# An expert layer that works on all eight experts for every token, changed to work on each token's two

**Profiler page.** The page is one execution under the profiler, slowest core; times in us unless marked ns, Lnnn a source line. Parts: engine busy times, 40 slices in busy tenths (PEclk is TensorE's granted clock), DMA queues, the critical chain, the costliest instruction groups (busy, mean ns, idle before and its releaser), DMA issues.

```text
span 2140.9 us, 35201 instructions
## 1 busy us (share of the span) xinstructions
PE 1959.9 (92%) x15802; PEld 1449.4 (68%) x15802; DVE 769.4 (36%) x1975; ACT 595.4 (28%) x919; POOL 76.2 (4%) x112
## 2 busy tenths in 40 slices
PE   6989998899989999898997899999979999999988
PEld 5767777677677776677775566666646666767666
DVE  3233334323433323432343221222125546445462
ACT  1132231332323223223222212112123434333332
POOL 0000000000000000000000000000000001000010
PEclk8799999999999999989998899999978999999999
DMA  8000000000000000000002000000010000000000
GB/s 236 1 1 1 1 1 1 1 1 1 1 1 1 1 1 1 2 1 2 1 34 86 0 1 1 1 1 0 5 35 1 1 8 1 1 8 1 9 1 8
DMA packets 8297, 24.77 MB, mean 12 GB/s; under 512 B 1001, under 2 KB 6092, under 8 KB 7155
## 3 DMA queue, kind: packets, MB, share of 16 engines
q1 hardware_dynamic: 8148, 22.54, 3.4%
HBM read 20.96 MB, written 1.57 MB: 11 GB/s over the span
## 4 chain that ended last, share of the span: by engine, by line
PE 83%; DVE 12%; ACT 3%; issue 1%; DMA 0%; POOL 0%; SPq 0%; DVEq 0%; ACTq 0%; POOLq 0%
PE ps L453 71%; DVE neg L1503 5%; PE ps L683 3%; PE ps L673 3%; PE ps L570 2%; ACT ring L1043 1%; PE ps L628 1%; PE ps L484 1%; PE ps L525 1%; DVE neg L1501 1%; PE ps L860 1%; PE ps L513 1%; DVE moms L1566 1%; DVE neg L1500 1%; ACT ou L1058 1%
## 5 line engine op out<-in xcount | busy, mean ns | idle before, releaser
L1043 ACT ACTIVATE ring<-ps 128x1024 f32<-128x1024 f32 (+1 forms) x240 | 232.7, 980 | 436.6 <-PE ps L453 363.6
L1503 DVE TENSOR_REDUCE neg<-ps 128x4 f32<-128x1024 f32 x192 | 234.5, 1225 | 273.3 <-PE ps L453 273.1
L453 PE MATMUL ps<-kz,qt 32*128 32x256 f32 x1152 | 167.7, 419 | 45.0 <-DVE negp L1495 22.6
L453 PE MATMUL ps<-qt,rw 128*128 128x512 f32 (+1 forms) x512 | 192.2, 632 | 0.9 <-DVE qt L1857 0.9
L453 PEld LDWEIGHTS ps<-lw,zone 128*128 128x128 f32 x1024 | 165.6, 190 | 21.2 <-issue 21.2
L453 PE MATMUL ps<-xt,lw 97*128 97x256 f32 x672 | 172.6, 409 | 7.8 <-ACT xp L1122 4.7
L453 PE MATMUL ps<-lw,zone 128*128 128x192 f32 x1024 | 174.4, 329 | 0.0
L453 PE MATMUL ps<-qm,kz 32*128 32x256 f32 x1152 | 167.6, 421 | 4.5 <-ACT pkp L1043 2.4
L453 PEld LDWEIGHTS ps<-xt,lw 97*128 97x128 f32 x672 | 130.2, 201 | 41.1 <-ACT xt L1078 9.7
L453 PEld LDWEIGHTS ps<-kz,qt 32*128 32x128 f32 x1152 | 93.9, 194 | 83.3 <-DVE neg L1503 30.2
L1908 DVE SCALAR_TENSOR_TENSOR x<-ps,cw,x 128x192 f32<-128x192 f32 x128 | 44.5, 411 | 280.1 <-PE ps L453 280.1
(11 more groups left out here) (228 smaller groups left out, 2809.5 us busy)
## 6 DMA issues: line engine op xcount, KB each, us to landing
lw<-in_lw SPq DMA_DIRECT2D x3, 720.0 KB
rw<-in_relw SPq DMA_DIRECT2D x1, 2048.0 KB
rw<-in_moe SPq DMA_DIRECT2D x1, 2048.0 KB, 7.6
lw<-in_moe SPq DMA_DIRECT2D x1, 1920.0 KB, 13.9
rw<-in_relw SPq DMA_DIRECT2D x1, 1792.0 KB
out<-xall SPq DMA_DIRECT2D x4, 384.0 KB, 2.6
lw<-in_lwb SPq DMA_DIRECT2D x1, 1440.0 KB
fc<-in_fc SPq DMA_DIRECT2D x2, 576.0 KB
```

What stands on the lines that cost most here:

```text
L453: return pe.matmul(o, w, m, start=start, stop=stop)
L1043: act.activation(dst, src, ACT.Exp).then_inc(*q.adds("exp_done"))
L1503: ins = dve.tensor_reduce(at, ps[:, b:b + 2, :].rearrange("p j (f k) -> p j f k", f=2), AX.X, ALU.max, negate=True)
```

**Starting point.**

| | us |
|---|---|
| median of 3 runs | 2143.72 (2131.91 to 2151.96) |
| profiled execution | 2142.87 |
| its span | 2140.9 |
| TensorE busy | 1959.9 (92%) |
| weight loads busy | 1449.4 (68%) |
| VectorE busy | 769.4 (36%) |
| ScalarE busy | 595.4 (28%) |
| GpSimd busy | 76.2 (4%) |
| mean granted TensorE clock | 0.951 of full speed |

**Computes.**

```
probs = softmax(flat @ router_w.T)                  # 8 experts
topk_probs, topk_idx = top_k(probs, 2)
importance = probs.sum(axis=0)                      # over all 2048 tokens
running = 1 + (1 - 0.9) * (importance - 1) + 0.01
balanced = topk_probs / running[topk_idx]
balanced = balanced / balanced.sum(-1)
h = silu(einsum('th,eih->tei', flat, w1))           # 192 -> 512, every expert
outs = einsum('tei,ehi->teh', h, w2)                # 512 -> 192
t = t + (take(outs, topk_idx) * balanced).sum(1)    # two of the eight are used
```

**Patch.** The two experts of every token are chosen as soon as the probabilities are there: for the first 12 tiles inside `chain_a1` of the last turn, for the last 4 after it (`choose`, small VectorE operations on all tiles at once). TensorE counts, for each token and expert, how many earlier tokens chose the same expert (`ranks`: a matmul with a strict triangle, and one with ones for each earlier tile), which with an expert's base row gives the token's place (`place`). GpSimd then writes each token's normalised row to its two places in a DRAM tensor `rows_by_expert` by indirect transfers of 128 rows (`scatter`: 2 a tile, 32 in all). That tensor, of 135 tiles, is filled with zeros at the start of the kernel.

From the counts VectorE builds a table of 39 tiles of 128 rows, enough for any split of 4096 rows over eight experts: each tile's first row, and where its expert's weights lie. SyncE reads the table into registers (`value_load`), fetches each tile's rows and first weights (384 KB) into rings of four, and stores each result over the rows it came from; TensorE also reads a register to address the second weights, which stay in SBUF. At the end GpSimd gathers each token's two result rows (`gather`, 8 indirect transfers a turn), and `first_b` adds them, scaled by their shares. The loads for stage b (`loads_b`) move from the start of the kernel to behind the fourth fetch. The old expert stage (`up`, `down`, `over`, `gates`, `experts`) goes. The diff, cut to its core:

```
@@ memory
+TILES = 2 * B * NTOK // 128 + E2 - 1
+PLACES = B * NTOK // 128
+        xin = ring[:, 0:4 * D].rearrange("p (i d) -> p i d", i=4)
+        xts = ring[0:CH, 768:768 + 3 * 256].rearrange("p (i c t) -> p i c t", i=3, c=2)
+        hds = ring[:, 1536:1536 + 3 * I2].rearrange("p (i m t) -> p i m t", i=3, m=4)
+        yst = ring[:, 3072:3072 + 4 * D].rearrange("p (i d) -> p i d", i=4)
+        moe1 = rw[0:CH, 0:4 * 2 * I2].rearrange("p (i c n) -> p i c n", i=4, c=2)
+        placed_rows = nc.dram_tensor("rows_by_expert", ((PLACES * E2 + E2 - 1) * 128, D), F32, kind="Internal").ap()
@@ SyncE
+            sp.wait_ge(blank, 1)
+            for e in range(E2):
+                rows = placed_rows[e * PLACES * 128:(e + 1) * PLACES * 128, :]
+                sp.dma_start(rows.rearrange("(p n) d -> p (n d)", p=128), late[:, 0:PLACES * D]).then_inc(zeroed, 16)
...
+            sp.wait_ge(tabled, 1)
+            sp.wait_ge(scattered, 16 * 2 * ALL)
+            def place(k):
+                return sp.value_load(table[0:1, 0, k:k + 1], min_val=0, max_val=(PLACES * E2 + E2 - 2) * 128)
+            def fetch(k):
+                if k >= 4:
+                    sp.wait_ge(turned, k - 3)
+                sp.dma_start(xin[:, k % 4, :], placed_rows[bass.ds(place(k), 128), :]).then_inc(tile_in[k % 4], 16)
+                if k >= 4:
+                    sp.wait_ge(up_mm, k - 3)
+                row = sp.value_load(table[0:1, 2, k:k + 1], min_val=0, max_val=CH * (E2 - 1))
+                sp.dma_start(moe1[:, k % 4, :, :], a["moe1"][bass.ds(row, CH), :, :]).then_inc(w_in[k % 4], 16)
+            for k in range(4):
+                fetch(k)
             for dst, src in loads_b:
                 sp.dma_start(dst, src).then_inc(ld_b, 16)
+            for k in range(TILES):
+                sp.wait_ge(y_ready, k + 1)
+                sp.dma_start(placed_rows[bass.ds(place(k), 128), :], yst[:, k % 4, :]).then_inc(tile_out[k % 4], 16)
+                if k + 4 < TILES:
+                    fetch(k + 4)
@@ TensorE
+            def ranks(t0, t1, n):
+                pe.wait_ge(chosen, n)
+                o = ps[:, 7, NTOK:NTOK + (t1 - t0) * E2]
+                last = mm(o, prior[:, :], both[:, t0:t1, :].rearrange("p i e -> p (i e)"), True, False)
+                for t in range(t0, t1 - 1):
+                    last = mm(..., ones[:, :], both[:, t, :].unsqueeze(1).to_broadcast([128, t1 - t - 1, E2]), ...)
...
+            def turn(k):
+                if k >= 2:
+                    pe.wait_ge(xts_ready, k - 1)
+                pe.wait_ge(tile_in[k % 4], 16 * (k // 4 + 1))
+                for c in range(2):
+                    last = pe.transpose(ps[0:CH, k % 2, c * 128:(c + 1) * 128], xin[:, k % 4, c * CH:(c + 1) * CH],
+                                        ident[:, :])
+                last.then_inc(turned, 1)
+            def up(k):
+                pe.wait_ge(w_in[k % 4], 16 * (k // 4 + 1))
+                if k >= 2:
+                    pe.wait_ge(hds_ready, k - 1)
+                pe.wait_ge(xts_ready, k + 1)
+                for m in range(4):
+                    for c in range(2):
+                        last = mm(ps[:, 2 + k % 2, m * 128:(m + 1) * 128],
+                                  moe1[:, k % 4, c, m * 128:(m + 1) * 128], xts[:, k % 3, c, :], c == 0, c == 1)
+                last.then_inc(up_mm, 1)
+            def down(k):
+                first = pe.value_load(table[0:1, 1, k:k + 1], min_val=0, max_val=4 * D * (E2 - 1))
+                if k >= 2:
+                    pe.wait_ge(y_ready, k - 1)
+                pe.wait_ge(hds_ready, k + 1)
+                for m in range(4):
+                    last = mm(ps[:, 4 + k % 2, 0:D], hds[:, k % 3, m, :],
+                              moe2[:, bass.ds(first + m * D, D)], m == 0, m == 3)
+                last.then_inc(down_mm, 1)
+            for k in range(TILES):
+                if k + 2 < TILES:
+                    turn(k + 2)
+                if k + 1 < TILES:
+                    up(k + 1)
+                down(k)
@@ ScalarE
+            for k in range(TILES):
+                act.wait_ge(up_mm, k + 1)
+                if k >= 3:
+                    act.wait_ge(down_mm, k - 2)
+                act.activation(hds[:, k % 3, :, :]..., ps[:, 2 + k % 2, :], ACT.Silu).then_inc(hds_ready, 1)
@@ GpSimd
+            def scatter(t0, t1, n):
+                pool.wait_ge(placed, n)
+                for t in range(t0, t1):
+                    for k in range(2):
+                        pool.indirect_dma_start(placed_rows[:, :], bass.IndirectOffsetOnAxis(slot[:, k, t:t + 1], 0),
+                                                xl[:, t, 0:D], None).then_inc(scattered, 16)
+            def gather(turn):
+                if turn >= 2:
+                    pool.wait_ge(combined, IMGS * (turn - 1))
+                for im in range(IMGS):
+                    for i in (2 * im, 2 * im + 1):
+                        for k in range(2):
+                            pool.indirect_dma_start(gy[:, turn % 2, k, i, :], None, placed_rows[:, :], ...)
...
                 for im in range(IMGS):
                     rstd_b(q, 0, im)
                     rstd_groups(q)
+                    if not more:
+                        scatter(im * LATE // 2, (im + 1) * LATE // 2, 1)
...
+            scatter(LATE, ALL, 2)
+            for n, landed in enumerate(tile_out):
+                pool.wait_ge(landed, 16 * len(range(n, TILES, 4)))
+            gather(0)
@@ VectorE, first_b and the stage
+                dve.wait_ge(gathered[q.coming % 2][im], 16 * 4 * (q.coming // 2 + 1))
+                for k in range(2):
+                    for i in (2 * im, 2 * im + 1):
+                        t = q.coming * TT + i
+                        ins = dve.scalar_tensor_tensor(out=xall[:, t, :], in0=gy[:, q.coming % 2, k, i, :],
+                                                       scalar=share[:, k, t:t + 1], in1=xall[:, t, :], ...)
...
+            for k in range(TILES):
+                if k + 2 < TILES:
+                    turned_in(k + 2)
+                dve.wait_ge(down_mm, k + 1)
+                if k >= 4:
+                    dve.wait_ge(tile_out[k % 4], 16 * (k // 4))
+                dve.tensor_copy(yst[:, k % 4, :], ps[:, 4 + k % 2, 0:D]).then_inc(y_ready, 1)
```

More of the change, by code:

```diff
@@ L1366, in _ @@
                 rstd_b(q, 1, im)
+            gather(1)
             for t in range(TURNS - 1):
@@ new lines, in _ @@
+            place(LATE, ALL)
+            here, until, tile = (steps0[0:1, u:v] for u, v in ((0, PLACES), (PLACES, PLACES + E2 * E2),
+                                                              (PLACES + E2 * E2, PLACES + E2 * E2 + TILES)))
+            full = steps[:, 0:E2 * PLACES].rearrange("p (e j) -> p e j", e=E2)
+            used, ends, first, own, start, at = (spans[:, 64 * n:64 * n + z] for n, z in enumerate(
+                (E2, E2, E2 * E2, TILES, TILES, TILES)))
+            sums = first.rearrange("p (e f) -> p e f", e=E2)
@@ new lines, in _ @@
+            after(dve.tensor_tensor(flags, tile.unsqueeze(2).to_broadcast([1, TILES, E2]),
+                                    ends.unsqueeze(1).to_broadcast([1, TILES, E2]), ALU.is_ge))
+            dve.tensor_reduce(own, flags, AX.X, ALU.add)
+            after(dve.tensor_tensor(marks, flags, used.unsqueeze(1).to_broadcast([1, TILES, E2]), ALU.mult))
+            after(dve.tensor_reduce(start, marks, AX.X, ALU.add))
+            after(dve.scalar_tensor_tensor(out=at, in0=own, scalar=float(PLACES), in1=start, op0=ALU.mult,
+                                           op1=ALU.subtract))
```

355 lines of the change are left out of this document (171 added, 184 removed).

**Estimate beforehand.** TensorE, busy 356.97 of 359.00 us, was taken to bound the expert layer. From the profiled 2142.87 us, 164 saved in that stage and 8 added elsewhere gave 1987 us, range 1940 to 2080.

**Effect.** Run time went down by 7.0%.

The changed kernel takes 1991.07 us (median of four runs, 1988.32 to 1995.95) against 2139.07 before in the same comparison (2131.91 to 2151.96): ratio 0.930, 95% interval 0.925 to 0.936. The forecast was 1987, within 1940 to 2080. The profiled execution took 1995.95 us, 147 less than the profiled one of before; its span is 1993.9.

| stretch | before | after | difference | forecast |
|---|---|---|---|---|
| start to the last probability written | 1175.82 | 1196.27 | +20.5 | +4.7 |
| expert stage, to the statistics of image 0 | 375.6 | 201.8 | -173.8 | -164 |
| from there to the end of the span | 589.5 | 595.8 | +6.3 | +3 |

The account below looks back on a forecast made before the run.

Parts of the forecast that it names:

- the round trip: Tile loop: copy, store, register loads, fetch and landing close over two steps, 8.5 us, so 4.3 us a step; chance 0.49.
- Entry: From the last probability at 1175.82 through ranking and indirect stores to tile 0's weights landing at 1198.7 us.
- the moved loads: Behind fetch 3: 1.5 us of SyncE and some 7 on the rings, claimed to be covered by tile 0's work.
- The first step: Tile 0 in the expert loop, at the lower clock with the `up` ahead of it: 10 us, ending at 1208.7.
- the clock's rise: Tile loop: 3 us added to the 163 us of 38 steps.
- The exit: After the last `down`, near 1375: copy, store, four gathers and four multiply-adds, ending at 1387 us.
- Elsewhere: Outside the expert stage: ranking passes 2.7 us, small VectorE operations 2, seven more images 3; together 8 us added.
- TensorE sets the step: Rival for the tile loop: register loads near 0.04 us, step about TensorE's 3.33 us, total 1953; chance 0.17.
- SyncE sets the step: Rival for the tile loop: register loads from 1.2 us on make SyncE's queue the bound, total 2010 to 2100; chance 0.10.
- The clock stays low: Rival for the tile loop: TensorE at the lower clock, step 6.6 us, 87 us more, total 2074; chance 0.18.
- Slower than before: Rival: slow register loads lengthen the step to 8.4 us and use up the saving, up to 2169; chance 0.06.
- v: Time of one SyncE register load in the tile loop, found in no profile row; taken as 0.85 us.

Follow-up runs that it names:

- fetch-first kernel: The changed kernel with SyncE fetching tile k+4 ahead of its wait for tile k's result, not behind the store; 1970.79 us, ratio 0.921.
- row kept: Fetch-first kernel with late loads in ten pieces, last MLP loads held behind the gathers, and each tile's first row staying in its register; 1951.28 us, ratio 0.908.
- the repeat: The changed kernel run once more, unedited; 1997.50 us, ratio 0.931.
- four more loads: The changed kernel with four register loads of unused value added per tile between store and fetch; 2049.48 us (one run).

**Why the prediction was right.**

**The total.** That 1987 came within 4 us of the median is in part luck. In the profiles the expert stage saved 9.8 us more than forecast and the rest cost 19 more, and the profiled run lies 9 above the forecast. The main step, that the round trip replaces TensorE as the bound, holds by itself.

**The bound, its place and its price.** TensorE bound the expert stage, its work shrank as counted, and the round trip took over. A step without a wait measures 3.32 us where 3.33 stood. The trip was put at 8.5 us for two steps and measured 8.0: 3.5 from the transposes to the end of the `down` two tiles behind instead of 3.33, the copy 0.39 from the end of `down` instead of 0.50, two loads with their hand-overs 0.75 each instead of 0.85, and 2.2 from the fetch's issue to the transposes instead of 2.6 (median landing 1.9). So 4.0 instead of 4.3 a step: 9.3 us over the 32 steps. That the cause is this trip, and not its parts' sum by chance, is shown by the runs that took it away (109.2), lengthened it (half a load per step) and lightened all but it (no change). The run that took two loads off the trip agrees in sign only: 6 us of the 17 to 22 expected. By the Trainium skill ("DMA: Bandwidth & Descriptors", Latency and other measured facts) a register load has a floor near 0.6 us; the runs agree roughly: 0.54 for an unused one, a little under that floor, and 0.75 from the end of the copy to the store.

**The other steps of the stage.** Entry: first `up` 24.8 us after the last probability, forecast 22.9 (the ten ranking passes there end at 1181.1 by their own terms, not 1181.4). What `up` waits for last is not the weights of tile 0, as forecast, but the rows of tile 1, which TensorE transposes ahead of it: issued at 1217.57, transposed at 1220.58. An indirect store takes 0.96 us and 0.30 to the next, 1.26 for the 1.01 that was taken, and lands in 2.3. TensorE's register load ahead of `down` costs nothing, as assumed: no gap stands between `up` and `down`. The last three steps, after the last fetch, wait for nothing: 8.3 us from the last transposes to the last copy, where three steps and a copy had been counted at 13.4. The weights' landing, 3.3 us, ends no wait.

**The step that failed: the moved loads.** "The four loads for the last layers, moved behind fetch 3, cost SyncE 1.5 us and the rings some 7 (...), both before 1210 and so behind this first step; without it they would delay tile 4 by up to 7." The first step was no cover: it took 7.5 us, not 10, because the clock rose within it, and it is over before the rings are free. The rows of tile 4 took 5.49 us to land, TensorE waited 4.75 us for them, and behind the wait it ran at the lower clock; without those loads the start is 7 us shorter. The forecast for the start, 25.9 us by its terms, met the measured 26.3 by luck: the clock's rise (3 us, which came within the first step) and the first step (10 for 7.5) had been put too high by nearly as much.

**The exit** was forecast at 11.8 us from the last copy to the statistics and took 14.3. The missing term is the 2 MB of the last layer's loads beside the gathers; without them it takes 10.6 to 11.3.

**Elsewhere** was put at 8 us and took 27. Of stage a's 20.5, 10.1 had arisen by 976.61. The stores of zeros at the start are not the cause: at 331.65 the changed kernel was 7 us ahead of the one before (338.69, the same root on GpSimd). In code that no variant edits, thirteen profiles of the changed kernel and its variants reach the root that opens the last pass at 957 to 985 us, nearly in the order of their mean clock up to 960 us (0.96 to 0.92); before's 966.47 lies among them. In the last pass 9.6 arose. The prediction counted 2.7 for the ranking passes and 2 for VectorE; what it left out is that a short hold-up of TensorE there can end in a stretch at the lower clock, in which passes take about twice as long (3.62 us for 1.99 behind the wait of 3.12 above). The early scatters on GpSimd cost nothing that can be seen: with them in place the pass took 69.0 in one profile, 68.5 before. How much of the 9.6 is the ranking passes and how much `choose`, the runs do not settle; with both moved the pass took 69.0 and 72.3 instead of 74.8 to 79.9. The last stage's 6.3 was not taken apart; from the statistics to the end the thirteen profiles range from 594 to 607 us.

**The rivals.** TensorE sets the step: not here; in the fetch-first kernel it and SyncE's queue do nearly alike, at 3.4 a step, and with the row kept it does alone, at 3.33. SyncE sets the step: no at three loads of 0.75; it does once the trip is out of the way and ten more issues stand in its queue, by 8 us. The clock stays low: no; in the steps its mean was 1.00 in the first profile, with waits of up to 1.8 us, and 0.97 in the repeat, with two short falls behind waits of 2.07 and 1.68. The rule in the Trainium skill ("TensorE: Matmul & The Clock Gate", HAM oscillation — how this bites in real kernels), short groups each starting at the lower clock behind a wait, is met at tile 4 (4.75 us of waiting, then 3.62 instead of 1.95) and partly with four more loads (clock 0.87), and in the changed kernel's steady steps not at all in one profile and twice in the other. Slower than before, from v = 2.4: no load came near it.

**What to carry to other kernels.**

When a loop over tiles goes through DRAM and reads its addresses from a table, count the way from a result to the next use of its buffer, with every register load and issue on it, and divide by the steps it spans (a ring of more than four tiles, which would stretch it over more steps, was not run); a fetch that needs the buffer but not the result belongs ahead of the wait for the result. Loads moved to "behind" something are costed against what is in the rings then, not against what the engines do: 2 MB beside one small transfer on the critical path cost 7 us in one place here and 3 in the other. Small operations put into a full stage cost more than their length where TensorE waits for the engine that carries them, and 0.5 to 4 us in the two profiles in which they stood where that engine waits for TensorE.

**What the runs showed of the hardware.**

The granted clock fell from 1.00 to 0.50 while TensorE was busy without a gap, in a row of passes of 8 to 96 columns (1006.40 to 1011.00 above), some 0.8 us after an idle time of 1.25 us; it also fell near there without those passes, so the cause is open. A register load on SyncE occupies 0.27 us, is followed by the next operation 0.3 us after its start, and costs 0.54 with its bounds check when nothing waits for it. Put into the critical path it added half of that to each step here (8.5 us over 32). The same code took 957 us in one profile and 985 in another, at a mean clock of 0.96 and 0.92 over the first 960 us; these 28 us are as much as most edits here were worth.
